# A second layer whose nine products are summed by adding DMAs, with one pointwise product a tile

### Which function is being tuned?

```python
def _L1_conv_ref(x, w_kg, b_kg, w_pw, b_pw):
    G, K, OC = (4, 3, 128)
    kernel = lax.conv_general_dilated(x, w_kg, (1, 1), ..., feature_group_count=G)
    kernel = (kernel + b_kg[None, :, None, None]).reshape(b, G, K * K, h, w)
    # patches: the nine shifted copies of x
    out = (patches * kernel[:, :, None]).sum(axis=3).reshape(b, c, h, w)
    out = lax.conv_general_dilated(out, w_pw, (1, 1), 'VALID', feature_group_count=G)
    return out + b_pw[None, :, None, None]

x = x + _L1_conv_ref(_gn(x), ...)   # then _gn(x) once more, for the third layer
```

### What was edited?

VectorE makes eight of the nine products in pairs: one instruction multiplies two adjacent PSUM banks with two windows. GpSimd issues two DMAs that add 128x1024 values each (taps 2, 3 onto 0, 1; taps 6, 7 onto 4, 5), adds these two sums itself, folds the pair to 128x512, and issues a third DMA that adds the ninth product. This ends one tile behind. TensorE applies the pointwise weights once, two tiles behind, and its order in a tile is new. Sums of x and of its squares for the next norm come from `update1` (an accumulated output) and from a Square of ScalarE, and the third layer's norm is computed from them, as the second layer's already was. Buffers `pair_sum` are added. The last tile is treated as before.

```diff
-BC_BANKS = 4
+SLOTS = 2
+TAP_PAIRS = (0, 2, 4, 6, 8)
+TAP_OPS = len(TAP_PAIRS)
...
+        pair_sum = [v.rearrange("p (k t) -> p k t", k=2) for v in (dft_flat[:, 2048:2048 + 2 * T], out_both)]
...
             def pointwise(t, p):
                 pe.wait_ge(S["x1_upd"], t + 1)
-                mm(bank[p][:, :], w_pw[:, :], prods[p][:, TAPS - 1, :], stop=False)
-                pe.wait_ge(S["sump_ready"], t + 1)
-                mm(bank[p][:, :], w_pw[:, :], prods[p][:, 0, :], start=False).then_inc(S["pw_ready"], 1)
+                pe.wait_ge(S["sump_ready"], 16 * (t + 1))
+                mm(bank[p], w_pw[:, :], pair_sum[p][:, 0, :]).then_inc(S["pw_ready"], 1)
...
+            def spread_taps(t, p, j):
+                k, g = TAP_PAIRS[j], TAP_OPS * t + j
+                pe.wait_ge(S["prod1_ready"], g + 1)
+                for i in range(k, min(k + 2, TAPS)):
+                    m = mm(bank[4 + 2 * (g % SLOTS) + i - k], tap_sel[:, i, :], hl[p][:, :])
+                m.then_inc(S["bc_ready"], 1)
+
             def tile1(t, p, seen, left):
-                for k in range(TAPS):
...
-                if seen:
-                    pointwise(t - 1, 1 - p)
+                pe.wait_ge(S["kl_ready"], t + 1)
+                spread_taps(t, p, 0)
+                spread_taps(t, p, 1)
+                if left:
+                    join_columns(t + 1, 0)
+                if not left:
+                    pointwise(t - 2, p)
+                spread_taps(t, p, 2)
+                if left:
+                    join_columns(t + 1, 1)
+                if left == 2:
+                    by_columns(t + 2, 0)
+                spread_taps(t, p, 3)
+                if left == 2:
+                    by_columns(t + 2, 1)
+                if not left:
+                    pointwise_taps(t, p, 0)
+                spread_taps(t, p, 4)
+                if left == 2:
+                    by_columns(t + 2, 2)
+                if seen == 2 and left:
+                    pointwise(t - 2, p)
...
+            def keep_squares1(t):
+                act.wait_ge(S["x1_upd"], t + 1 + RING)
...
+                act.activation(squares[t % 2], px(t), ACT.Square, bias=neg_mean,
+                               accum_out=tile_sums[:, 1, t:t + 1]).then_inc(S["stats_done"], 1)
...
             def tile1(t, p, seen, left):
-                pr = prods[p]
-                for half in range(2):
-                    pool.wait_ge(S["prod1_ready"], TAPS * t + 4 * (half + 1) + BC_BANKS)
-                    lo = 4 * half
-                    pool.tensor_tensor(pr[:, lo:lo + 2, :], pr[:, lo:lo + 2, :], pr[:, lo + 2:lo + 4, :],
-                                       ALU.add).then_inc(S["addp_done"], 1)
-                pool.wait_ge(S["addp_done"], 3 * t + 2)
-                pool.tensor_tensor(pr[:, 0:2, :], pr[:, 0:2, :], pr[:, 4:6, :],
-                                   ALU.add).then_inc(S["addp_done"], 1)
-                pool.wait_ge(S["addp_done"], 3 * t + 3)
-                pool.tensor_tensor(pr[:, 0, :], pr[:, 0, :], pr[:, 1, :], ALU.add).then_inc(S["sump_ready"], 1)
-            tiles(tile1, TILES - 1)
+                pr, last = prods[p], prods[1 - p]
+                if left:
+                    pool.wait_ge(S["prod1_ready"], TAP_OPS * t + 2 + SLOTS)
+                    if t:
+                        pool.wait_ge(S["added_low"], 16 * t)
+                    pool.dma_start(pr[:, 0:2, :], pr[:, 2:4, :], accum_op=ALU.add).then_inc(S["added_low"], 16)
+                else:
+                    pool.wait_ge(S["added_low"], 16 * t)
+                if seen:
+                    pool.wait_ge(S["added_high"], 16 * t)
+                    if t >= 3:
+                        pool.wait_ge(S["pw_ready"], t - 2)
+                    pool.tensor_tensor(pair_sum[1 - p], last[:, 0:2, :], last[:, 4:6, :], ALU.add).then_inc(S["addp_done"], 1)
+                if left:
+                    pool.wait_ge(S["prod1_ready"], TAP_OPS * t + 4 + SLOTS)
+                    pool.dma_start(pr[:, 4:6, :], pr[:, 6:8, :], accum_op=ALU.add).then_inc(S["added_high"], 16)
+                if seen:
+                    pool.wait_ge(S["addp_done"], t)
+                    pool.tensor_tensor(pair_sum[1 - p][:, 0, :], pair_sum[1 - p][:, 0, :], pair_sum[1 - p][:, 1, :],
+                                       ALU.add).then_inc(S["fold_done"], 1)
+                    pool.wait_ge(S["fold_done"], t)
+                    pool.wait_ge(S["prod1_ready"], TAP_OPS * t + SLOTS)
+                    if t >= 2:
+                        pool.wait_ge(S["sump_ready"], 16 * (t - 1))
+                    pool.dma_start(pair_sum[1 - p][:, 0, :], last[:, 8, :], accum_op=ALU.add).then_inc(S["sump_ready"], 16)
+            tiles(tile1)
...
+            def by_taps(t, p, j):
+                k, g = TAP_PAIRS[j], TAP_OPS * t + j
+                if t >= 2 and k == 8:
+                    dve.wait_ge(S["sump_ready"], 16 * (t - 1))
+                if t >= 2 and k == 0:
+                    dve.wait_ge(S["addp_done"], t - 1)
...
             def update1(t, p):
                 dve.wait_ge(S["pw_ready"], t + 1)
                 dve.scalar_tensor_tensor(out=px(t), in0=bank[p][:, :], scalar=b_pw, in1=px(t),
-                                         op0=ALU.add, op1=ALU.add).then_inc(S["x1_upd"], 1)
-
-            def stats1(t):
-                dve.wait_ge(S["x1_upd"], t + 1 + RING)
-                tile_stats(t)
+                                         op0=ALU.add, op1=ALU.add, accum_out=tile_sums[:, 0, t:t + 1]).then_inc(S["x1_upd"], 1)
...
             def tile1(t, p, seen, left):
...
+                by_taps(t, p, 0)
+                if left:
+                    low_columns(t + 1)
+                by_taps(t, p, 1)
+                if t >= 3:
+                    update1(t - 3, 1 - p)
+                if not left:
+                    update1(t - 2, p)
+                by_taps(t, p, 2)
+                by_taps(t, p, 3)
+                if left:
+                    rest(t + 1, 1 - p)
+                by_taps(t, p, 4)
                 if t == W2_AT + 2:
                     mix_weights(0)
             tiles(tile1)
```

More of the change, by code:

```diff
@@ L54 @@
 TURN_LAG, DFT_LAG, TURNED_LAG, KEEP_LAG = 1, 2, 3, 4
-BY_COLUMNS_AT, LOW_AT, JOIN_AT, REST_AT = (4, 5, 6), 0, (1, 3), 6
 PADW = W + 2
@@ L235, in build @@
         w_scaled = arena0[:, 12 * C:12 * C + HALVES * C]
-        arena = sb("arena", [C, 24324 + ROWS * PAIRS - 2 * T + 8 * MODES - RING * TAPS * T])
+        arena = sb("arena", [C, 24324 + ROWS * PAIRS - 2 * T + 8 * MODES - RING * TAPS * T + 2 * T])
         take = carve(arena)
@@ L252, in build @@
         win = [take(6 * PADW).rearrange("p (r w) -> p r w", r=6) for _ in range(2)]
-        out_buf = [take(T) for _ in range(2)]
+        out_both = take(2 * T)
+        out_buf = [out_both[:, T * k:T * (k + 1)] for k in range(2)]
         over = take(2 * T)
@@ L269, in build @@
         mid2 = take(ROWS * PAIRS).rearrange("p (r j) -> p r j", r=ROWS)
+        col_kept, kern_kept = take(T), take(T)
         o_t = take(T).rearrange("p (j k) -> p j k", j=4)
@@ L294, in build @@
         assert 3 * SIZE <= TAPS * T
-        bank = [ctx.enter_context(nc.psum_tensor(f"bank{k}", [C, T], F32)) for k in range(8)]
+        psum = ctx.enter_context(nc.psum_tensor("psum", [C, 8 * T], F32))
+        bank = [psum[:, T * k:T * (k + 1)] for k in range(8)]
         work0, work1 = bank[0], bank[1]
@@ L314, in build @@
             selectors win1 bycol_ps byhigh_ready bylow_ready kern_ready kh_ready kl_ready bc_ready prod1_ready addp_done
-            sump_ready pw_ready x1_upd
-            avg_ready se1_ps se1_ready se2_ps seexp_ready seadd_ready se_ready
+            col_kept kern_kept fold_done sump_ready added4 added_low added_high tail_sum pw_ready x1_upd
+            dmean_ready avg_ready se1_ps se1_ready se2_ps seexp_ready seadd_ready se_ready
             w_rounded w_split w_halved w_mixed win2 v_ready2 v_high2 v_low2 conv2_ready mid_ready2 mixed2 conv2_done x2_upd
@@ L359, in _ @@
             sp.sem_inc(S["x1_upd"], RING)
-            sp.sem_inc(S["prod1_ready"], BC_BANKS)
+            sp.sem_inc(S["prod1_ready"], SLOTS)
             at = 0
@@ L458, in group_norm @@
                 pe.wait_ge(S["mv_ready"], s)
-                if layer == 1:
+                if layer in (1, 2):
                     mm(work0[:, 0:2], groupmat, totals).then_inc(S["gmean_ps"], 1)
@@ L614, in pointwise, with pointwise_taps @@
                 pe.wait_ge(S["x1_upd"], t + 1)
-                mm(bank[p][:, :], w_pw[:, :], prods[p][:, TAPS - 1, :], stop=False)
-                pe.wait_ge(S["sump_ready"], t + 1)
-                mm(bank[p][:, :], w_pw[:, :], prods[p][:, 0, :], start=False).then_inc(S["pw_ready"], 1)
+                pe.wait_ge(S["sump_ready"], 16 * (t + 1))
+                mm(bank[p], w_pw[:, :], pair_sum[p][:, 0, :]).then_inc(S["pw_ready"], 1)
+            def pointwise_taps(t, p, j):
+                for k in range(TAP_PAIRS[j], min(TAP_PAIRS[j] + 2, TAPS)):
```

(79 more changed lines are left out.)

### What does the profiler show before the change?

The page is one execution under the profiler, slowest core; times in us unless marked ns, Lnnn a source line. Parts: engine busy times, 40 slices in busy tenths (PEclk is TensorE's granted clock), DMA queues, the critical chain, the costliest instruction groups (busy, mean ns, idle before and its releaser), DMA issues.

```text
span 2382.6 us, 23949 instructions; the slowest of 8 cores (2377.3 to 2382.6 us)
## 1 busy us (share of the span) xinstructions
PE 1800.5 (76%) x6990; PEld 820.7 (34%) x6990; DVE 2219.6 (93%) x2218; ACT 1416.8 (59%) x2337; POOL 2028.6 (85%) x658
## 2 busy tenths in 40 slices
PE   4577777677777767777776777777479999799888
PEld 1122222222222222222222222222135555598776
DVE  4799999999999999999999999999979999799866
ACT  1666776777677777666777776676532222365433
POOL 1599999999999999999999999999959899665465
PEclk9788888888888888888888888888799999899999
DMA  5777776677777666777766677776610000000001
GB/s 166 122 116 108 116 120 100 102 114 120 107 112 125 99 102 114 118 108 115 121 101 101 110 122 108 111 126 101 105 42 1 0 0 1 1 13 13 12 27 45
DMA packets 121570, 205.31 MB, mean 86 GB/s; under 512 B 21728, under 2 KB 27104, under 8 KB 120544
## 3 DMA queue, kind: packets, MB, share of 16 engines
q1 hardware_dynamic: 120960, 203.18, 51.8%
q10 hardware_dynamic: 480, 0.60, 0.2%
HBM read 12.86 MB, written 4.19 MB: 7 GB/s over the span
## 4 chain that ended last, share of the span: by engine, by line
POOL 25%; issue 16%; PE 15%; DVE 15%; ACT 13%; SPq 9%; DMA 6%; ACTq 0%; POOLq 0%; DVEq 0%
PE bank L445 15%; POOL arena L1121 14%; SPq L372 9%; DVE arena L1309 5%; POOL over L1140 5%; DMA arena<-arena 5%; ACT bank L803 3%; DVE arena L1321 3%; POOL over L1143 3%; DVE v_part L1451 2%; ACT L882 1%; POOL over L1146 1%; ACT bank L885 1%; ACT arena L897 1%; ACT L808 1%
## 5 line engine op out<-in xcount | busy, mean ns | idle before, releaser
L1309 DVE TENSOR_TENSOR_SCAN arena<-bank,state,arena 128x512 f32<-128x512 f32 x1024 | 1224.9, 1259 | 3.3 <-ACT bank L803 2.0
L1121 POOL TENSOR_TENSOR arena<-arena 128x2048 f32<-128x2048 f32 x254 | 1145.0, 4538 | 3.1 <-DMA arena<-arena 3.1
L803 ACT ACTIVATE bank<-arena,small 128x512 f32<-128x512 f32 x1024 | 699.5, 688 | 417.6 <-DVE arena L1309 413.5
L445 PE MATMUL bank<-arena,w_early 128*128 128x512 f32 x960 | 544.3, 691 | 60.6 <-ACT arena L860 37.1
L1131 POOL TENSOR_TENSOR arena<-arena 128x2048 f32<-128x2048 f32 x96 | 433.9, 4519 | 85.8 <-ACT state L789 85.8
L445 PE MATMUL bank<-arena,w_c 128*128 128x512 f32 x704 | 394.2, 695 | 120.8 <-DVE arena L1329 120.3
L445 PE MATMUL bank<-arena,small 128*32 128x512 f32 x2048 | 294.2, 670 | 216.6 <-DVE arena L1321 207.5
L1321 DVE TENSOR_TENSOR arena<-arena,bank 128x2048 f32<-128x2048 f32 x159 | 359.8, 2263 | 14.3 <-PE bank L445 14.2
L445 PEld LDWEIGHTS bank<-arena,w_early 128*128 128x128 f32 x960 | 196.8, 220 | 415.9 <-issue 371.1
L445 PEld LDWEIGHTS bank<-arena,w_c 128*128 128x128 f32 x704 | 154.1, 224 | 316.2 <-issue 163.2
L445 PE MATMUL bank<-v_part,w_hl 128*128 128x256 f32 x1728 | 226.4, 291 | 13.9 <-DVE v_part L1451 13.7
(11 more groups left out here) (148 smaller groups left out, 1903.3 us busy)
## 6 DMA issues: line engine op xcount, KB each, us to landing
arena<-arena SPq DMA_DIRECT2D x512, 256.0 KB, 4.7
arena<-arena SPq DMA_DIRECT2D x764, 64.0 KB, 4.0
xres<-in_x SPq DMA_DIRECT2D x7, 1024.0 KB, 16.7
out<-arena SPq DMA_DIRECT2D x16, 256.0 KB, 2.0
arena<-over SPq DMA_DIRECT2D x32, 64.0 KB
arena<-in_w SPq DMA_DIRECT2D x2, 576.0 KB, 5.5
xres<-in_x SPq DMA_DIRECT2D x2, 512.0 KB, 25.0
arena<-in_conv_rows SPq DMA_DIRECT2D x1, 512.0 KB, 25.6
```

The source lines that it names most:

```text
L445: return pe.matmul(dst, lhs, rhs, start=start, stop=stop)
L803: act.activation(da_ps[i % DA_BANKS][:, :], delta_rep[h][:, d, :], ACT.Exp, scale=a_neg[:, QUADS * k + d:QUADS * k + d + 1]).then_inc(S["d ...
L1121: pool.tensor_tensor(chain[q % X_BUFS], du_rep[h], b_sb[g].unsqueeze(1).broadcast_to([C, QUADS, T]), ALU.mult).then_inc(S["drive_ready"], 1)
L1309: dve.tensor_tensor_scan(x, da_ps[i % DA_BANKS][:, :], x, state[:, QUADS * k + d:QUADS * k + d + 1], ALU.mult, ALU.add).then_inc(S["scan_r ...
```

### What were the times without the change?

| what | value |
|---|---|
| time before, median of 3 (lowest, highest) | 2389.06 us (2388.13, 2477.77) |
| profiled execution: time, span | 2384.42 us, 2382.6 us |
| busy, share of the span: PE, DVE, ACT, POOL | 76%, 93%, 59%, 85% |
| 1880 to 1940 us, of 60 us: PE, DVE, ACT, POOL busy | 59.13, 58.33, 16.22, 58.90 |
| granted TensorE clock in that stretch | 1.00 |
| share of the DMA engines in that stretch | 0.00 |

### What did the forecast say?

It took a loop through the high adding DMA (issue, landing, large addition) to bind the second layer at 7.8 us a tile instead of 8.5. 31 tiles x 0.7 = 21 us less gave 2368 us, range 2343 to 2425.

### Did it help?

Run time went down by 1.1%.

The changed kernel took 2360.10 and 2362.80 us; the plain median of its four executions, 2391.56 us, holds two in which the cores of a die had a lower clock, and the comparisons leave such executions out. Beside the kernel before on the same chips the ratio is 0.9892, 95% interval 0.9863 to 0.9920. That is about 26 us less.

The account below looks back on a forecast made before the run.

Parts of the forecast that it names:

- GpSimd sets the tile before, at 8.5 us, with VectorE close behind at 8.1: Second layer, before the change: GpSimd's four additions fill 8.5 us a tile back to back; VectorE needs 8.1 us.
- GpSimd's new work is about 6.7 us, with issues estimated at 1 us: Second layer, GpSimd: two additions of 3.7 us and three DMA issues at 1 us each, 6.7 us a tile.
- A pair of products costs about 1.21 us, so nine products fall from 6.1 to 5.5 us: Second layer, VectorE: four products of 1024 at about 1.21 us and one of 512 take 5.5 instead of 6.1 us.
- A loop through the high DMA binds, at 7.8 to 8.1 us: Second layer: issue 1, landing 4.7 and the previous tile's large addition 2.4 make 8.1 us a tile, taken as 7.8.
- VectorE would need about 7.0 us: Second layer, VectorE: with paired products and 0.68 us of statistics moved to ScalarE, about 7.0 us a tile.
- TensorE loses one of two pointwise products: Second layer, TensorE: one of two pointwise products goes; no size was given.
- 31 tiles times 0.7 us, start and end even: Second layer: 31 tiles each 0.7 us shorter, 21 us less; start, end and the norm behind the layer unchanged.
- Slower, 16 us a tile, if adding DMAs run at half the rate of copies: Second layer, DMAs: 1.31 MB a tile at half of 165 GB/s, kernel 2620 us; slower by over 2% had chance 0.22.

### Why was the prediction right?

The measured ratio 0.9892 is 26 us; 21 us, no change beyond 2%, had been predicted, and the time lay in the range. **The main cause of the outcome:** before, GpSimd's four additions, back to back, held most of the 32 tiles of the second layer at 8.49 us, while VectorE and TensorE needed at most 8.15: four tiles in a row went at 8.14 to 8.15 us while GpSimd, at its own 8.5, was still falling behind them. The change makes all three lighter, and the tile ends at 7.60 us, where VectorE's loop through TensorE (7.60) and TensorE's own work (7.56) are level. With VectorE's loop or TensorE alone made still lighter the tile fell by at most 0.04 us, with both it fell to 7.36.

In the changed kernel's order of work the two other reliefs are needed as well as GpSimd's. With the pointwise product made twice, and nothing else different, a tile took 8.46 us and the kernel 0.9997 of its time before (0.9986 to 1.0007). With its old work given back to VectorE it took 8.41 us and 0.9994 (0.9965 to 1.0024). With GpSimd's additions and the second pointwise product back it took 8.46 us and 0.9993 (0.9983 to 1.0004); there TensorE's two products alone give the 8.46, and GpSimd took 8.49 for the same work. The relief of GpSimd by itself, in the old order of TensorE's work, wasn't run; from the tiles of 8.15 us I estimate that a tile would stop at about that.

- *GpSimd sets the tile before, at 8.5 us, with VectorE close behind at 8.1.* Right for most tiles: 8.49 us, and GpSimd was busy 98.20 of 100 us; VectorE's pace shows in the tiles of 8.15. Apart from the first two, nine spacings were below 8.4 us, in which GpSimd was still falling behind and did not hold the others.
- *GpSimd's new work is about 6.7 us, with issues estimated at 1 us.* Right: from its first record to its last in a tile it was 6.6 us. An issue takes 0.87 us of GpSimd's time where no record overlaps it, and the additions stayed at 2.39 and 1.28 us.
- *A pair of products costs about 1.21 us, so nine products fall from 6.1 to 5.5 us.* The record of a pair is 1.218 us long, as said, but the saving was mis-sized: ends of records overlap, and back to back a product adds 0.60 us and a pair 1.13, so pairing saves about 0.3 us a tile and not 0.6.
- *A loop through the high DMA binds, at 7.8 to 8.1 us.* This step failed. I put 1 us of issue on top of the time from issue to landing, which already holds the issue. Landing (4.8 us for 512 KB) and addition (2.4) make at most 7.2 us, under the measured tile of 7.60. With the bytes of all DMAs halved landing fell to 3.4 us and the tile stayed at 7.60.
- *VectorE would need about 7.0 us.* Wrong as a floor. The sum's own terms, 8.1 less 0.6 and 0.68, give 6.8; VectorE was busy 7.3 us a tile. And operations alone are no floor: the first pair of a tile can't start until TensorE has spread the kernels that VectorE's last-but-one operation finished, 1.67 us from that operation's start. With this turn in it VectorE's loop is 7.60 us. A ninth product shortened by 0.4 us left the tile where it was, since it lies in that turn.
- *TensorE loses one of two pointwise products.* The prediction named it and gave it no price, and that is the gap that mattered most: it took TensorE for an engine with room. The product costs 0.90 us, and with it the changed kernel gains nothing. TensorE's busy row alone could not have told: it was 8.33 us in tiles of 8.49 and 8.06 in tiles of 8.15, with the same work.
- *31 tiles times 0.7 us, start and end even.* The layer's loop fell by 28.1 us: 21.4 in 29 of the 31 spacings, 0.74 each, and 6.7 in the two around the mixing of weights. There two VectorE operations took 0.56 instead of 2.58 us each, now that GpSimd's additions didn't run beside them; no term stood for that. That 0.74 is so near 0.7 is luck: the step of the late tiles was taken too small (8.49 to 7.60 is 0.89), and nine tiles before were shorter than the 8.5 that was counted for all. The end of the layer grew by 2.6 us, as the last tiles wait for the adding DMAs of the tiles ahead.
- *Slower, 16 us a tile, if adding DMAs run at half the rate of copies.* Didn't happen: they moved 173 GB/s at 94% of the engines' time, no less than the 165 GB/s worked out from the queue of before.

So the size came out near for a reason that was partly another, which is luck: the tile I gave to the DMA's loop (7.8) lay close to the one that TensorE and VectorE share (7.6), and 6.7 us came from the mixing of weights, which the sum left even. What the new order of TensorE's work contributes by itself wasn't tried.

The Trainium skill, DMA: Bandwidth & Descriptors, "Anatomy of one DMA — SWDGE (gpsimd) path", fits a DMA issued by GpSimd as 2.0 us and the bytes over 436 GB/s. By that, 512 KB would land in an estimated 3.2 us. The trace doesn't agree for these adding DMAs: 4.8 us for 512 KB and 3.4 us for 256 KB, so about 187 GB/s for the part that grows with size. Collectives: The Full Stack of the Trainium skill, "The bandwidth ceiling: the fold count and why AG ≠ RS ≠ AR", says of a reduce-scatter that its add needs two source reads and that it so runs at about half of an all-gather's rate. 187 is 0.43 of 436, which would fit that; it is an estimate, as no plain copy by GpSimd's queue was run here to compare.

### What carries over to other kernels?

When an engine bounds a stage, write down what every other engine needs for it, with the turns between engines in it. Look for tiles in which the bounding engine doesn't hold the others, behind a start or a long wait: they show the pace of the next engine, here 8.15 us behind 8.49. A busy share doesn't: TensorE's was 98 to 99% in tiles of both lengths. A relief pays only down to the next limit, and a reordering moves these: with its old work VectorE let a tile pass in 8.15 us before and in 8.41 in the changed kernel. To ask whether an engine sets the pace, add work to it as well as take some away: two shortenings on VectorE said little, one doubled product on TensorE settled it. Where two engines are level, only making both lighter moves the tile. And a sum that comes out near the measured time proves none of its terms.

### What did the hardware show that I had not expected?

- An adding DMA of 512 KB between SBUF buffers landed in 4.8 us, 256 KB in 3.4 to 3.6 and 128 KB in 2.7, and together they moved 173 to 178 GB/s when the 16 engines were 94 to 97% busy.
- Issuing one costs GpSimd about 0.87 us. The records of issues and of additions behind them overlap by 0.3 to 0.6 us, so that both look longer (1.08 us, 1.80 against 1.28 at 128x512, 2.63 against 2.40 at 128x1024); with nothing issued ahead the additions were 1.27 and 2.39 us.
- Two VectorE additions of 128x384 within SBUF took 2.58 us each while GpSimd's additions ran beside them, in the kernel before and in the run that gave GpSimd its additions back (2.62 and 2.58), and 0.56 in the changed kernel and the others with adding DMAs.
- One VectorE instruction over two adjacent PSUM banks (128x1024) took 1.22 us, with 1.13 us more for each further one back to back, and reading the accumulated sum of `update1` 0.08 us.
